# Half of each quantised attention unit scaled into 16-bit integers and transposed as two-byte words

**Trace summary.** How to read it: one execution, slowest core, us unless ns; L and a number is a source line. 1 busy time by engine, 2 the same in 40 slices (tenths; PEclk the granted TensorE clock), 3 DMA queues, 4 the chain that set the end, 5 groups by cost and what they waited for, 6 DMA issues and landing times.

```text
span 137.3 us, 2928 instructions; the slowest of 8 cores (135.1 to 137.3 us)
## 1 busy us (share of the span) xinstructions
PE 121.4 (88%) x885; PEld 79.9 (58%) x895; DVE 104.3 (76%) x307; ACT 92.5 (67%) x192; POOL 81.5 (59%) x181
## 2 busy tenths in 40 slices
PE   0799899996875997999899999999998998999992
PEld 0245345453443765666669887558774655777681
DVE  5665698998999999999999935875996997831401
ACT  2212466977657898879889966399658697865260
POOL 7422009796859699889879941554366676920400
DMA  3599500000000000000000000000000000000011
GB/s 103 136 151 263 180 2 0 0 0 5 0 5 0 0 5 0 0 2 5 0 0 5 0 2 0 0 0 5 2 2 0 5 0 0 0 5 0 0 38 38
DMA packets 3629, 3.30 MB, mean 24 GB/s; under 512 B 491, under 2 KB 2847, under 8 KB 3615
## 3 DMA queue, kind: packets, MB, share of 16 engines
q1 hardware_dynamic: 3039, 2.52, 6.5%
q10 hardware_dynamic: 576, 0.61, 2.5%
HBM read 2.86 MB, written 0.26 MB: 23 GB/s over the span
## 4 chain that ended last, share of the span: by engine, by line
PE 48%; DVE 27%; issue 11%; POOL 8%; ACT 4%; POOLq 0%; DVEq 0%
PE probsT L1438 8%; PE probsT L1431 8%; DVE exp L1166 6%; PE scores_or_hidden L1399 5%; PE prelude L1500 5%; PE out L1462 4%; DVE neg_max L1115 4%; DVE sums L1139 4%; PE scores_or_hidden L1479 4%; POOL exp L997 3%; PE prelude L1364 2%; PE prelude L1353 2%; DVE neg_max_low L1122 2%; POOL rstd L960 2%; PE scores_or_hidden L1414 2%
## 5 line engine op out<-in xcount | busy, mean ns | idle before, releaser
L997 POOL TENSOR_SCALAR exp<-exp,inv_sums_dw 128x77 f32<-128x77 f32 (+1 forms) x96 | 32.5, 356 | 6.3 <-DVE inv_sums_dw L1159 3.5
L989 POOL TENSOR_TENSOR half_sums<-exp 128x312 f32<-128x312 f32 (+1 forms) x24 | 23.6, 985 | 16.6 <-ACT exp L1281 11.0
L1431 PE MATMUL probsT<-ident,exp 128*77 128x128 f32 (+1 forms) x192 | 29.0, 279 | 3.0 <-issue 1.2
L1431 PEld LDWEIGHTS probsT<-ident,exp 128*77 128x77 f32 (+1 forms) x192 | 21.5, 145 | 10.2 <-issue 6.9
L1438 PE MATMUL probsT<-zeros,identb 128*128 128x512 bf16 x63 | 20.5, 432 | 5.2 <-DVE head_of_channel L1011 4.2
L1115 DVE TENSOR_REDUCE neg_max<-scores_or_hidden 128x8 f32<-128x616 f32 (+1 forms) x24 | 22.3, 928 | 1.1 <-PE scores_or_hidden L1399 0.9
L1301 ACT ACTIVATE z_intT<-probsT,flip_c 128x512 bf16<-128x512 f32 (+1 forms) x32 | 21.6, 681 | 2.0 <-PE probsT L1431 1.9
L1291 ACT ACTIVATE exp<-exp,inv_sums_dw 128x77 f32<-128x77 f32 (+1 forms) x56 | 17.1, 361 | 3.3 <-DVE inv_sums_dw L1156 1.6
L1281 ACT ACTIVATE exp<-scores_or_hidden,c_scores 128x1024 f32<-128x1024 f32 (+1 forms) x16 | 15.1, 941 | 1.7 <-PE scores_or_hidden L1414 1.7
L1236 ACT ACTIVATE normedT<-prelude,columns 128x128 f32<-128x128 f32 (+2 forms) x15 | 7.6, 509 | 12.0 <-PE prelude L1353 11.5
L1139 DVE TENSOR_REDUCE sums<-half_sums 128x8 f32<-128x312 f32 (+1 forms) x24 | 12.8, 532 | 2.2 <-POOL half_sums L989 2.2
(11 more groups left out here) (92 smaller groups left out, 218.2 us busy)
## 6 DMA issues: line engine op xcount, KB each, us to landing
w_att<-in_w_att SPq DMA_DIRECT2D x2, 256.0 KB, 9.2
ff_w<-in_ff_w SPq DMA_DIRECT2D x1, 512.0 KB, 10.8
mlp_w<-in_mlp_w SPq DMA_DIRECT2D x2, 256.0 KB, 11.2
rows<-in_rows ACTq DMA_DIRECT2D x1, 320.0 KB, 9.3
x<-in_x SPq DMA_DIRECT2D x2, 128.0 KB, 3.5
w_att<-in_w_att ACTq DMA_DIRECT2D x1, 256.0 KB, 3.4
ff_w<-in_ff_w SPq DMA_DIRECT2D x1, 256.0 KB, 12.0
out_x<-x SPq DMA_DIRECT2D x2, 128.0 KB, 1.8
```

The lines of the kernel that those rows point to most:

```text
L989: pool.tensor_tensor(halves[:, u.k % 2, :, 0:ne // 2], e[:, :, 0:ne // 2], e[:, :, ne // 2:ne], ALU.add).then_inc(s_half, 1)
L997: last = pool.tensor_scalar(e, e, rr[:, u.k % 2, h:h + 1], rounding(u), ALU.mult, ALU.add)
L1431: last = pe.transpose(pT[0:u.keys, h * P:(h + 1) * P], E[u.layer > 0][:, u.k % RING, h, 0:u.keys], ident[:, :])
```

**Timings so far.**

| what | value |
|---|---|
| time, median of 3 runs | 142.06 us (140.13 to 142.19) |
| the profiled execution's own time | 139.26 us |
| span of the profiled execution, slowest core | 137.3 us (cores 135.1 to 137.3) |
| busy: TensorE matmuls, VectorE, ScalarE, GpSimd | 121.4, 104.3, 92.5, 81.5 us |
| chain that ended last, shares | TensorE 48%, VectorE 27%, issue 11%, GpSimd 8%, ScalarE 4% |

**Task.**

```python
def _fq(x, delta, zp, n_bits):
    xi = _round_ste(x / delta) + zp
    xq = jnp.clip(xi, 0.0, 2.0 ** n_bits - 1.0)
    return (xq - zp) * delta

def _attn(x, ctx, wq, wk, wv, wo, bo, dq, dk, dv, dw):
    ...
    sim = jnp.einsum('bhid,bhjd->bhij', _fq(q, dq, 128.0, 8), _fq(k, dk, 128.0, 8)) * SCALE
    attn = jax.nn.softmax(sim, axis=-1)
    out = jnp.einsum('bhij,bhjd->bhid', _fq(attn, dw, 0.0, 8), _fq(v, dv, 128.0, 8))
    out = out.transpose(0, 2, 1, 3).reshape(b, n, D)
    return out @ wo + bo
```

**Change tried.** In a quantised unit the first four heads are scaled, one by VectorE and three by ScalarE, into a new tile `N` of unsigned 16-bit integers, which rounds them on the way out; before, VectorE and ScalarE took two heads each in the first layer and three and one in the second. GpSimd keeps the last four in both forms. The four integer tiles are transposed under a two-byte type, side by side in half a bank, and VectorE reads them back with a minimum of 255 in a new stage `zu`; ScalarE's reading of that half is gone. As these four heads are no longer flipped, their values are not negated, and the offset matmul covers only the other four heads (32 rows of the output in place of 64). The lists of all engines are laid anew; TensorE's has 39 `keep` in place of 63.

```diff
-NORM = ((2, 2, 4), (3, 1, 4), (0, 4, 4))
+NORM = ((1, 3, 4), (1, 3, 4), (0, 4, 4))
...
-TENSOR_ORDER = """keep 0 0 0 0 0 0 0
-T a1.0
+TENSOR_ORDER = """T a1.0
+proj a1.0
+val a1.0
 keep 0
-proj a1.0
-keep 0 0 0 0 0
-val a1.0
-keep 0 0 0
 T a1.2
 S 0
+keep 0
 proj a1.2
 S 1
-keep 0 0 0
+fold 0
 val a1.2
...
+        N = [sb("steps%d" % n, [P, 2, QH, n], U16) for n in (P, M)]
...
+        def steps_transposed(u):
+            return pT[0:u.keys, 0:QH * P // 2]
...
-                dve.tensor_scalar(
-                    vbd[L][:, QH * job.of.start:QH * job.of.stop, :].rearrange("j q (h e) -> j q h e", h=QH)[:, :, :, 0:DH],
-                    low.rearrange("j (q h d) -> j q h d", h=QH, d=DH), QMAX, -1.0, ALU.min, ALU.mult).then_inc(s_v, 1)
+
+                for part, sign in ((0, 1.0), (1, -1.0)):
+                    last = dve.tensor_scalar(
+                        vbd[L][:, QH * job.of.start + part:QH * job.of.stop:2, :]
+                        .rearrange("j q (h e) -> j q h e", h=QH)[:, :, :, 0:DH],
+                        low.rearrange("j (q h d) -> j q h d", h=QH, d=DH)[:, part::2, :, :],
+                        QMAX, sign, ALU.min, ALU.mult)
+                last.then_inc(s_v, 1)
...
                 dve.wait_ge(s_rr, u.k + 1)
+                wait(dve, s_pT, 2 * (u.k - 2) + 1)
                 for h in heads_of(u, "dve"):
-                    e = E[u.layer > 0][:, u.k % RING, h, 0:u.keys]
-                    last = dve.tensor_scalar(e, e, rr[:, u.k % 2, h:h + 1], rounding(u), ALU.mult, ALU.add)
+
+                    last = dve.tensor_scalar(N[u.layer][:, u.k % 2, h, :], E[u.layer][:, u.k % RING, h, 0:u.keys],
+                                             rr[:, u.k % 2, h:h + 1], None, ALU.mult)
                 last.then_inc(s_xd, 1)
+
+            def steps_read(u):
+                dve.wait_ge(s_pT, 2 * u.k + 1)
+
+                wait(dve, s_pv, u.k - 1)
+                dve.tensor_scalar(zT[0:u.keys, u.k % 2, 0:QH * P], steps_transposed(u).bitcast(U16), PMAX, None,
+                                  ALU.min).then_inc(s_zd, 1)
...
                 for h in heads_of(u, "act"):
                     e = E[u.layer > 0][:, u.k % RING, h, 0:u.keys]
-                    last = act.activation(e, e, ACT.Copy, scale=rr[:, u.k % 2, h:h + 1], bias=rounding(u))
+
+                    scaled = N[u.layer][:, u.k % 2, h, :] if u.quantised else e
+                    last = act.activation(scaled, e, ACT.Copy, scale=rr[:, u.k % 2, h:h + 1])
...
-                    last = pe.transpose(pT[0:u.keys, h * P:(h + 1) * P], E[u.layer > 0][:, u.k % RING, h, 0:u.keys],
-                                        ident[:, :])
+                    if u.quantised and j == 0:
+                        last = pe.transpose(steps_transposed(u).bitcast(BF16)[:, h * P:(h + 1) * P],
+                                            N[u.layer][:, u.k % 2, h, :].bitcast(BF16), identb[:, :])
+                    else:
+                        last = pe.transpose(pT[0:u.keys, h * P:(h + 1) * P], E[u.layer > 0][:, u.k % RING, h, 0:u.keys],
+                                            ident[:, :])
...
-                    lo = 64 * u.half
-                    pe.matmul(oT_ps[lo:lo + 64, :], vint[L][:, u.b, lo:lo + 64], full[0:u.keys, :],
+                    q = 2 * u.half + 1
+                    pe.matmul(oT_ps[32 * q:32 * q + 32, :], vint[L][:, u.b, 32 * q:32 * q + 32], full[0:u.keys, :],
                               start=True, stop=False, skip_group_check=True)
```

More of the change, by code:

```diff
@@ L10 @@
 BF16 = mybir.dt.bfloat16
+U16 = mybir.dt.uint16
 CORES = 8
@@ L46 @@
            ("L1_xattn_Wq", "L1_xattn_Wkv", "L1_xattn_Wproj"))
-TENSOR_ORDER = """keep 0 0 0 0 0 0 0
-T a1.0
+TENSOR_ORDER = """T a1.0
+proj a1.0
+val a1.0
 keep 0
-proj a1.0
-keep 0 0 0 0 0
-val a1.0
-keep 0 0 0
 T a1.2
 S 0
+keep 0
 proj a1.2
 S 1
-keep 0 0 0
+fold 0
 val a1.2
-fold 0
 T c2
@@ L69 @@
 S 2
+keep 0
 proj c2
-keep 0 0 0
+S 3
+keep 0
+fold 2
 val c2
-S 3
-fold 2
-keep 0
 pT 0 1
@@ L78 @@
 fold 3
-pT 2
-pv 0
-keep 3 3
-pT 3
-fold 4
+keep 2
+pT 2 3
+fold 4
+keep 4
+pv 0
 S 5
+pv 1
 pT 4
-pv 1
-keep 5 5
 projout 0
+pT 5
 S 6
-pT 5
 fold 5
-keep 6 6 6 6
-pT 6
+keep 6
+pv 2
+pT 6
+keep 7
+S 7
+pT 7
 T a2.0
-pv 2
-S 7
+fold 6
 proj a2.0
-pT 7
-fold 6
-keep 8
-pv 3
-keep 8 8 8
-T c3
-pT 8 9
-projout 1
+keep 8 8
+pv 3
+pT 8
+keep 9
+projout 1
+T c3
+pT 9
 fold 7
 proj c3
+pT 10
 S 8
-pT 10 11
+pT 11
+S 9
+keep 12
 val c3
-S 9
+fold 8
 pv 4
@@ L114 @@
 pv 5
-pT 12
+keep 12
 proj a2.1
-fold 8
 projout 2
-pT 13
-keep 14 14
+pT 12 13
 S 10
 fold 9
+pv 6
 pT 14 15
@@ L125 @@
 fold 10
-pv 6 7
+keep 16
+pv 7
 T a2.2
-keep 16 16
 projout 3
 proj a2.2
-fold 11
+keep 16
 pT 16
@@ L134 @@
 pT 17
-S 12
-keep 18
+fold 11
 pT 18
 T a2.3
+S 12
 pv 8
+S 13
 pT 19
-S 13
 fold 12
+pT 20
 proj a2.3
-pT 20
 pv 9
+fold 13
+keep 21
 pT 21
-fold 13
 projout 4
 S 14
+keep 22
 pT 22
-pv 10
+S 15
 keep 23
 pT 23
-S 15
 fold 14
-pT 24
-pv 11
-keep 25
+pv 10 11
+pT 24 25
 T f1.0
-keep 25 25
-pT 25
+projout 5
 fold 15
-hidden f1.0.0
-projout 5
+hidden f1.0.0 f1.0.1
+keep 26
+pv 12
 pT 26
-hidden f1.0.1 f1.0.2
+hidden f1.0.2 f1.0.3
 pT 27
-hidden f1.0.3
-pv 12
-ffout f1.0.0 f1.0.1
+ffout f1.0.0 f1.0.1 f1.0.2
 pT 28
-ffout f1.0.2
+ffout f1.0.3
 pT 29
 pv 13
-ffout f1.0.3
 pT 30
@@ L183 @@
 T a3.0
+keep 32
 pv 15
+proj a3.0
 keep 32
-proj a3.0
 projout 7
+T a3.1
 S 16
-T a3.1
-S 17
-proj a3.1
-keep 32 32 32 32
+proj a3.1
+keep 32 32
+S 17
+keep 32 32 32
 T f1.2
-keep 32 32 32 32 32 32 32
-hidden f1.2.0 f1.2.1 f1.2.2 f1.2.3
+hidden f1.2.0 f1.2.1 f1.2.2
 pT 32
+hidden f1.2.3
+pT 33
 ffout f1.2.0
-pT 33
 S 18
@@ L202 @@
 pT 34 35
-pv 16 17
+pv 16
+keep 36 36
+pv 17
 T a3.2
+keep 36 36
+proj a3.2
+keep 36
 projout 8
 keep 36
-proj a3.2
-keep 36 36
-S 20
+S 20 21
 pT 36
-S 21
+keep 37
 pT 37
+keep 38
 S 22
 pT 38
+keep 39
+pT 39
 pv 18
-pT 39
+keep 40 40
 S 23
-keep 40 40
-pT 40
+keep 40
+pT 40 41
 pv 19
-pT 41
+pT 42
 projout 9
-keep 42 42 42
-pT 42
 keep 43
+pT 43
 pv 20
-pT 43 44 45
+keep 44 44
+pT 44 45
 pv 21
 pT 46
-T f2.0
 projout 10
 pT 47
+T f2.0
+pv 22
 hidden f2.0.0
-pv 22
+pv 23
 hidden f2.0.1
-pv 23
-hidden f2.0.2
 projout 11
 ffout f2.0.0
-hidden f2.0.3
+hidden f2.0.2 f2.0.3
 ffout f2.0.1 f2.0.2 f2.0.3
-keep 48 48 48 48
 T f2.2
[L244 to L248, removed]
+hidden f2.2.0 f2.2.1 f2.2.2 f2.2.3
+ffout f2.2.0 f2.2.1 f2.2.2 f2.2.3"""
 VECTOR_ORDER = """stats a1.0
 normed a1.0
+const 0
 stats a1.2
-const 0
 normed a1.2
@@ L262 @@
 lo 1
+keys a1.2
 qval a1.2
-keys a1.2
 max 2
@@ L267 @@
 ri 0
+rr 0
 lo 2
-rr 0
+max 3
+xd 0
+quant c2
 sums 1
-xd 0
+lo 3
 ri 1
-max 3
+zu 0
 rr 1
-quant c2
-lo 3
-xd 1
 max 4
 sums 2
+xd 1
 ri 2
@@ L282 @@
 rr 2
+zu 1
+xd 2
 keys c2
-xd 2
 sums 3
@@ L289 @@
 rr 3
+stats a2.0
+zu 2
 lo 5
-stats a2.0
 max 6
@@ L295 @@
 normed a2.0
+stats c3
 ri 4
-stats c3
+lo 6
 rr 4
-lo 6
+sums 5
+zu 3
+xd 4
+ri 5
+normed c3
+rr 5
 max 7
[L301 to L304, removed]
+zu 4
+res 1
 lo 7
-rr 5
+stats a2.1
 xd 5
 quant a2.0
-res 1
-stats a2.1
 sums 6
+zu 5
 ri 6
@@ L314 @@
 max 8
-xd 6
 normed a2.1
+lo 8
 sums 7
-max 9
-lo 8
 qval c2
 ri 7
-lo 9
+xd 6
 rr 7
+max 9
 res 2
 quant a2.1
+zu 6
+lo 9
 xd 7
@@ L328 @@
 max 10
+sums 8
+zu 7
 lo 10
+ri 8
+rr 8
 normed a2.2
+sums 9
+xd 8
 max 11
[L332 to L336, removed]
 ri 9
-xd 8
 res 3
@@ L341 @@
 stats a2.3
+lo 11
+xd 9
+sums 10
+zu 8
+normed a2.3
 quant a2.2
[L343 to L346, removed]
+zu 9
 ri 10
 rr 10
+max 12
+xd 10
 lo 12
-xd 10
 sums 11
 max 13
+lo 13
 ri 11
+zu 10
 rr 11
-lo 13
+sums 12
+quant a2.3
+res 4
+ri 12
 xd 11
-quant a2.3
-sums 12
-res 4
+rr 12
 max 14
-ri 12
+zu 11
 lo 14
-rr 12
+sums 13
+xd 12
 stats f1.0
-xd 12
+ri 13
 max 15
+lo 15
+rr 13
 normed f1.0
[L368 to L371, removed]
+zu 12
+res 5
 xd 13
@@ L374 @@
 ri 14
-res 5
 rr 14
-xd 14
[L378 to L382, removed]
+stats f1.1
+zu 13
+gate f1.0.0 f1.0.1
+sums 15
+gate f1.0.2
+ri 15
+xd 14
+gate f1.0.3
 rr 15
-gate f1.0.2
+zu 14
 xd 15
-gate f1.0.3
+ffres f1.0
 normed f1.1
-ffres f1.0
+zu 15
 stats a3.0
-gate f1.1.0
+res 6
+gate f1.1.0 f1.1.1
 normed a3.0
-res 6
-gate f1.1.1 f1.1.2 f1.1.3
+gate f1.1.2 f1.1.3
 ffres f1.1
@@ L405 @@
 rr 16
-gate f1.2.0
 sums 17
-gate f1.2.1 f1.2.2 f1.2.3
+gate f1.2.0 f1.2.1
+rr 17
+gate f1.2.2 f1.2.3
 copyE 16
-rr 17
 max 18
@@ L417 @@
 normed a3.2
+sums 18
 shift 19
-sums 18
 rr 18
@@ L431 @@
 rr 20
-shift 22
 copyE 19
 sums 21
+rr 21
+shift 22
 max 23
-rr 21
 shift 23
+copyE 20
 sums 22
-copyE 20
+res 9
 rr 22
-res 9
 stats f2.0
+copyE 21
 sums 23
 rr 23
-copyE 21
+copyE 22
 normed f2.0
-copyE 22
 res 10
@@ L464 @@
 y c2
-yv c2
 xa 0
 exp 2
-relu 0
+relu 1
 xa 1
-relu 1
 exp 3
-relu 2
 xa 2
@@ L476 @@
 oT 0
-relu 4
+relu 5
 xa 3
 exp 5
-relu 5
+yv c2
+relu 7
 hT a2.0
-relu 6
+xa 4
 y a2.0
-xa 4
-relu 7
 exp 6
 oT 1
+xa 5
 hT c3
-relu 8
-xa 5
 relu 9
@@ L493 @@
 y c3
-relu 10 11
+relu 11
+xa 6
 yv c3
-xa 6
 hT a2.1
 oT 2
-relu 12
+exp 8
 y a2.1
-exp 8
+relu 13
 xa 7
-relu 13
 exp 9
-relu 14 15
+relu 15
 exp 10
@@ L510 @@
```

(76 more changed lines are left out.)

**Effect.** Run time went down by 4.1%.

| what | before | after |
|---|---|---|
| time, median of 4 runs | 141.98 us (140.13 to 142.19) | 135.12 us (134.9 to 135.62) |
| ratio | | 0.959, 95% interval 0.947 to 0.970 |
| the profiled execution's own time | 139.26 us | 134.9 us |
| its span, slowest core | 137.3 us | 133.1 us |
| busy: TensorE, VectorE, ScalarE, GpSimd | 121.4, 104.3, 92.5, 81.5 us | 110.8, 99.6, 90.4, 80.8 us |

The change made the kernel 4.1% faster, more than the range allowed. TensorE's list holds 73 `keep` before and 42 after, 31 fewer, and not 63 and 39.

The account below looks back on a forecast made before the run. The prediction took VectorE to bound the quantised attention (about 20 to 67 us) and TensorE 70 to 80 us. With VectorE even, 142.06 - 1.0 (transposes) - 1.5 (clock-keeping) - 0.3 (waits) gave 139.3 us, range 136.3 to 143.3.

Parts of the forecast that it names:

- The direction: Whole kernel: faster, from 142.06 to 139.3 us; chances 0.42 faster, 0.38 within 2%, 0.20 slower.
- the price of the new read: Quantised units: each of VectorE's 16 two-byte reads of the transposed half takes 0.43 us, 6.9 us together.
- VectorE comes out even: Quantised attention: VectorE gives up 7.5 us of scaled heads, takes 6.9 us of reads and 0.6 us of value copies.
- 1.0 us for TensorE's transposes: Full TensorE stretch, 70 to 80 us: four transposes at half of 0.44 us save 1.0 us over four or five groups.
- 0.3 us for shorter waits: Between engines: shorter waits save 0.3 us.
- a busy share of 98%: Quantised attention, about 20 to 67 us: VectorE sets the pace, busy 9.76 of 10 us from 60 to 70.
- 1.5 us from fewer clock-keeping matmuls at the start: Ahead of the first value projection: five such matmuls of 2.13 us leave the chain, of which 1.5 us is counted saved.
- The stretch left out: Behind the quantised attention: the float layer and two feed-forward stages keep their work; no saving was counted there.

**Why the prediction was too small.**

The main cause of the measured gain: two-byte words let VectorE read half of each quantised unit in 0.41 us in place of 0.68, and TensorE transpose four heads in 0.23 us in place of 0.44 to 0.46, in lists laid anew with it. With four-byte words in otherwise the same kernel the time went back from 135.1 to 140.5 us, no better than the kernel before (ratio 1.004). With VectorE's read alone made as long as with four-byte words it was 139.9 us, with TensorE's transposes alone issued twice 136.9. So VectorE's part is the larger: 3.3 us of the span against 1.9 on cores whose clock held (mean granted clock above 0.993), and 4.8 against 1.8 us by the medians. The words need their lists: the new arithmetic in the old lists took 141.6 us, and the old arithmetic in the new lists 140.2.

**The direction and the price of the new read were right.** The prediction put the read at 0.43 us, by an estimate between 0.34 and 0.68; it took 0.41. It had VectorE give up 7.5 us of scaled heads and take over 6.9 us of reads; 7.9 and 6.6 were measured. The Trainium skill, in "VectorE: DVE Perf Modes", under "The perf-mode tier table (the rule you actually need)", allows an operation with a scalar up to twice the rate on an operand in the accumulation memory (PSUM), and under "Why PSUM operands drop a tier" only the single rate for four-byte words. The traces agree: 407 against 677 ns for 512 columns. A read of 256 two-byte columns took 275 ns, so 256 more cost 135 ns, 0.53 ns for each column; with the same fixed part of 140 ns the four-byte read comes to 1.05 ns for each, an estimate.

**The step that failed first: from "VectorE comes out even" to almost nothing won in the quantised layers.** The prediction compared VectorE's new load with its old one and left 1.0 us for TensorE's transposes, counted only where TensorE was full, and 0.3 us for shorter waits; between the first row maximum and the end of the first feed-forward unit 2.9 us were won. The term for the transposes was too small: issued twice they cost 1.9 us. The old arithmetic run in the new lists shows that the balance was the wrong thing to look at: VectorE was busy 98.7 us there, 0.9 less than in the changed kernel, and yet the stretch took 65.6 us against 61.5 on the slowest cores, and 64.6 on the one core that kept its clock. The even balance held and was not what set the time. Besides the transposes the change takes 16 of ScalarE's 32 reads off the chain across engines; how the 3.1 us between 64.6 and 61.5 divide between the transposes, these reads and their order was not isolated.

**The row that misled: a busy share of 98%.** The kernel before kept VectorE busy 9.76 of 10 us, and the prediction took that for work. Part of it seems not to have been work: the old arithmetic in the new lists, with the same VectorE operations, was busy 98.7 us where the kernel before was busy 104.3. The 16 small subtractions of 8 columns alone took 5.8 us before, 3.0 in the new lists. The trace shows what the long ones have in common. On the slowest core of the kernel before eight of the 16 took 0.28 to 0.76 us, and six of these ended 0.02 to 0.03 us after an addition of `half_sums` on GpSimd that was running when they began, as here:

```profile
62.70 0.84 POOL L989 TENSOR_TENSOR half_sums<-exp 128x312 f32<-128x312 f32 x1
...
62.87 0.69 DVE L1122 TENSOR_TENSOR neg_max_low<-neg_max 128x8 bf16<-128x8 f32 x1
```

So busy time seems to hold waiting here. In the old arithmetic in the new lists only one of the 16 is long (0.62 us), and it too ends 0.02 us after such an addition. No run moved GpSimd's additions alone, and the other 2.8 us of the 5.6 us of busy time stay open.

**The step with the wrong sign: 1.5 us from fewer clock-keeping matmuls at the start.** The first row maximum came at 15.2 us on the slowest core before and after, so nothing was won up to there. Taking 17 of 19 such matmuls out of the kernel before made it slower, 143.0 us (ratio 1.020): they stood in the chain, but the projections behind them run at 0.67 us for a pair where they bring the clock up in time, and at 1.19 where not. On the slowest core of the kernel before the clock came up too late for the first projections as well, but it was up before the first row maximum; in the changed kernel, on its slowest core, it came only at about 20 us. There the two additions behind the first row maximum (`fold`) run at half pace; first that core, core 7, then core 2, which has its first row maximum at the same time:

```profile
17.86 1.03 PE L1430 MATMUL scores_or_hidden<-neg_max,identb 128*128 128x512 bf16 x2
18.69 1.06 PE L1430 MATMUL scores_or_hidden<-neg_max_low,identb 128*128 128x512 bf16 x2
```

```profile
17.59 0.60 PE L1430 MATMUL scores_or_hidden<-neg_max,identb 128*128 128x512 bf16 x2
18.03 0.60 PE L1430 MATMUL scores_or_hidden<-neg_max_low,identb 128*128 128x512 bf16 x2
...
75.30 0.28 DVE L1210 TENSOR_TENSOR x<-prelude,x 128x128 f32<-128x128 f32 x1
```

Core 2 ends the first feed-forward unit at 75.30 us and core 7 at 76.65, so the late clock costs the slowest core about 1.3 us against core 2, inside the 61.5 us of its quantised stretch. The changed kernel with the early matmuls put back was not run.

**The stretch left out: the float layer.** The prediction said that it keeps its work. It does, and it still took 28.9 us in place of 30.2. The old arithmetic in the new lists takes 28.9 too, and the new arithmetic in the old lists 30.2, so these 1.3 us come from the order alone.

**What stays open.** The two profiled executions differ by 4.4 us and the medians by 6.9. In other executions of the kernel before, the time exceeded the slowest core's span by 2.8 to 3.0 us (medians of 13 and 19), in all four of the changed kernel by 1.8, and in every other variant by 1.8 to 1.9 (medians): about 1 us of the gain lies outside what the spans show, and no run here explains it. The rest is that the kernel before took 142 us beside the changed one and 140.3 beside the experiments; against the latter the gain would be 3.7% in place of 4.1%.

**What to carry to other kernels.**

Cut the width of what an engine must read out of the accumulation memory before moving the reading between engines: here four-byte against two-byte words decided 5 us of 140, and the new share of heads or the order without them won nothing. A change of prices and the order of the lists belong together: either one alone left the time at 140.2 to 141.6 us, both gave 135.1. A balance of one full engine's busy time is no forecast where the chain passes through several engines, and busy time is no fixed amount of work: the same 16 subtractions took 5.8 us in one order and 3.0 in another.

**What the runs showed of the hardware that was not expected.**

Eight cores with the same program differ at the start: in the kernel before, the same pair of projections took 0.67 us on core 0 and 1.19 on core 4, though both had the same matmuls ahead of it from 4.2 us on. The Trainium skill, in "TensorE: Matmul & The Clock Gate", under "What's actually happening", has TensorE start at 1.2 GHz by default; the trace agrees in the durations, while the granted clock of the profile reads 1.00 there. Later in the kernel the granted clock fell to 0.50 (1.2 GHz) for a while on some cores, as from 48 to 51 us on one core of the changed kernel with VectorE's read made as long as with four-byte words. It did so on about half of the cores of the kernel before (115 of 216, by a mean granted clock of 0.993 or less), on 27 of 80 with the longer read, and on 1 of 32 in the changed kernel; cores with the fall had a span 1.8 us longer with the longer read and 0.9 us longer with four-byte words. In the kernel with the longer read it followed a stretch in which VectorE was full and TensorE was busy 1.03 of 2 us. Such a stretch alone doesn't settle it: in the old arithmetic in the new lists TensorE was busy 0.17 of 2 us from 30 to 32 us on core 2, whose clock then fell, and 0.02 of 2 us on core 7, whose clock stayed.
